# A fused attention and gated feed-forward kernel: cleared products first, other orders at both ends, last batch in halves

### Which function is being tuned?

```python
xn = layernorm(x)                                    # over the 128 features
xQK = xn @ QK
attn = softmax(xQK @ xn.T / sqrt(128))
s = (attn @ xn) @ VO
gate, up = xn @ (w_gate/127).T, xn @ (w_up/127).T    # int weights, hidden 384
g = silu((silu(gate) * up) @ (w_down/127).T)
out = x + s * g
```

### What was edited?

- VectorE clears a tile `warm` as its first work, and TensorE multiplies it by itself nine times into `gate_ps`, which is overwritten afterwards.
- The first gate and up products of batch 0 are made in two halves.
- The load of the down weights moves from ScalarE's queue to SyncE's.
- The first three steps of every engine get another order, and the last four, which came from `step` (the loop's order), are written out in an order of their own.
- The last batch is worked in halves from the product of the probabilities to the end, with banks of its own for each half; the product with VO goes to `score_ps`, no longer to `ffn_ps`.
- `reciprocal` outside the loop waits for all four tiles of the exponential.

The diff, cut to its core:

```diff
+        av_ps = [front_ps, gate_ps]
+        back_ps = [up_ps, front_ps]
+        down_ps = [ffn_ps, probsT_ps[0]]
...
             with eng.Fori(1, PAIRS - 1) as pair:
                 for p in range(2):
                     step(pair * 2 + p, pair, p)
-            for b in range(BATCHES - 2, BATCHES + 2):
-                step(b, b // 2, b % 2)
...
 # SyncE
+            sp.dma_start(wd_i[:, :], w_down_t.rearrange("(j p) d -> p j d", p=P)).then_inc(wd_loaded, 16)
+            sp.wait_ge(wu_loaded, 16)
...
 # TensorE
+            def gate_up_half(half):
+                if half == 0:
+                    pe.wait_ge(wg_ready, 1)
+                    pe.wait_ge(wu_ready, 1)
+                pe.wait_ge((xT_lo_half_ready, xT_lo_ready)[half], 1)
+                s = halves[half]
+                product(gate_ps[:, s], [(wg[:, :P], xT_hi[0][:, s]), (wg[:, :P], xT_lo[0][:, s])])
+                last = product(up_ps[:, s], [(wu[:, :P], xT_hi[0][:, s]), (wu[:, :P], xT_lo[0][:, s])])
...
+            def attend_half(half):
...
+                s, p = halves[half], (BATCHES - 1) % 2
+                for k in range(TILES):
+                    done = product(av_ps[half][:, :HALF], [(xv_hi[p][:, k, :], probsT_hi[p][:, k, s]),
+                                                           (xv_hi[p][:, k, :], probsT_lo[p][:, k, s]),
+                                                           (xv_lo[p][:, k, :], probsT_hi[p][:, k, s])],
+                                   start=k == 0, stop=k == TILES - 1)
...
+            def down_half(half, j):
...
+                done = product(down_ps[half][:, :HALF], [(wd[:, j, :], h_hi[p][j][:, s]), (wd[:, j, :], h_lo[p][j][:, s])],
+                               start=j == 0, stop=j == HT - 1)
...
+            def project_vo_half(half):
+                for i in (half, half + 2):
+                    pe.wait_ge(exp_done[i], BATCHES)
+                if half == 0:
+                    pe.wait_ge(av_lo_half_ready, 1)
+                else:
+                    pe.wait_ge(av_lo_ready, BATCHES)
+                s = halves[half]
+                product(score_ps[half][:, :HALF], [(vo_hi[:, :], av_hi[:, s]), (vo_hi[:, :], av_lo[:, s]),
+                                                   (vo_lo[:, :], av_hi[:, s])]).then_inc((attn_half_done, attn_done)[half], 1)
...
+            pe.wait_ge(warm_ready, 1)
+            for _ in range(9):
+                nc.tensor.matmul(gate_ps[:, :], warm[:, :P], warm[:, :], start=True, stop=True)
             pe.wait_ge(ident_ready, 1)
...
             project_q_half(0)
-            gate_up(0, 0, 0)
+            gate_up_half(0)
+            project_q_half(1)
+            gate_up_half(1)
+            scores(0, 0, 1)
             scores(0, 0, 0)
...
             run_steps(pe, step)
+            attend(LAST - 2, 1, 3)
+            scores(LAST - 1, 0, 3)
+            gate_up(LAST - 1, 0, 2)
+            down(LAST - 2, 1, 0)
+            turn_x(LAST, 1)
+            down(LAST - 2, 1, 1)
+            down(LAST - 2, 1, 2)
...
+            turn_probs(LAST, 3)
+            gate_up(LAST, 1, 2)
+            project_vo(LAST - 1)
+            turn_probs(LAST, 2)
+            attend_half(0)
+            turn_back(LAST - 1)
+            attend_half(1)
+            down_half(0, 0)
+            down_half(0, 1)
+            down_half(0, 2)
+            down_half(1, 0)
+            down_half(1, 1)
+            down_half(1, 2)
+            project_vo_half(0)
+            project_vo_half(1)
+            turn_back_half(0)
+            turn_back_half(1)
...
 # ScalarE, after the loop, the last lines
+            scale_rows(LAST - 1, 0)
+            av_part_half(0)
+            av_part_half(1)
+            tanh_ffn_half(0)
+            tanh_ffn_half(1)
...
 # VectorE
+            nc.vector.memset(warm[:, :].bitcast(F32), 0.0).then_inc(warm_ready, 1)
...
             run_steps(dve, step)
...
+            probsT_part(LAST, 1, 2)
+            av_part_half(0)
+            av_part_half(1)
+            gate_ffn_half(0)
+            times_attention_half(0)
+            gate_ffn_half(1)
+            reciprocal(LAST, 1)
+            times_attention_half(1)
+            final_half(0)
+            final_half(1)
```

More of the change, by code:

```diff
@@ L55, in gated_attention_kernel @@
         ident = sb("ident", [P, P])
+        warm = sb("warm", [P, T], F32R)
         eps = sb("eps", [P, TILES])
@@ L132, in gated_attention_kernel @@
         last_done = sem("last_done")
+        av_half_done, av_hi_half_ready, av_lo_half_ready = (
+            sem("av_half_done"), sem("av_hi_half_ready"), sem("av_lo_half_ready"))
+        down_half_done, tanh_f_half_done, gT_half_done = (
+            sem("down_half_done"), sem("tanh_f_half_done"), sem("gT_half_done"))
+        attn_half_done, sgT_half_done, back_half_done = (
+            sem("attn_half_done"), sem("sgT_half_done"), sem("back_half_done"))
+        LAST = BATCHES - 1
         x0_half_loaded = sem("x0_half_loaded")
@@ L299, in _ @@
             run_steps(pool, step)
+            xv_hi_part(LAST - 1, 0)
+            xv_lo_part(LAST - 2, 1)
+            h_part(LAST - 2, 1, 1)
+            h_part(LAST - 2, 1, 2)
+            centre(LAST, 1)
+            variance_plus_eps(LAST, 1)
+            inverse_deviation(LAST)
+            normalise(LAST, 1)
+            h_part(LAST - 1, 0, 0)
+            add_x(LAST - 3)
+            h_part(LAST - 1, 0, 1)
+            xv_lo_part(LAST - 1, 0)
+            xv_hi_part(LAST, 1)
+            h_part(LAST - 1, 0, 2)
+            xv_lo_part(LAST, 1)
+            h_part(LAST, 1, 0)
+            add_x(LAST - 2)
+            h_part(LAST, 1, 1)
+            h_part(LAST, 1, 2)
+            add_x(LAST - 1)
         @block.tensor
@@ L324, in turn_x_half @@
                 last.then_inc((xT_half_done, xT_done)[half], 1)
+            def gate_up_half(half):
[6 more added lines that the diff above has]
+                last = product(up_ps[:, s], [(wu[:, :P], xT_hi[0][:, s]), (wu[:, :P], xT_lo[0][:, s])])
+                if half == 1:
+                    last.then_inc(gate_up_done[0], 1)
             def project_q_half(half):
@@ L419, in turn_back @@
                 last.then_inc(back_done, 1)
+            def attend_half(half):
+                if half == 0:
+                    pe.wait_ge(xv_lo_ready, BATCHES)
+                    pe.wait_ge(av_lo_ready, BATCHES - 1)
+                else:
+                    pe.wait_ge(h_done[HT - 1], BATCHES)
+                for i in (2 * half, 2 * half + 1):
+                    pe.wait_ge(probsT_lo_ready[i], BATCHES)
+                s, p = halves[half], (BATCHES - 1) % 2
[4 more added lines that the diff above has]
+                                   start=k == 0, stop=k == TILES - 1)
+                done.then_inc((av_half_done, av_done)[half], 1)
@@ new lines, in down_half @@
+            def down_half(half, j):
+                if half == 0 and j == 0:
+                    pe.wait_ge(scaled_done, BATCHES - 1)
+                if half == 1 and j == 0:
+                    for i in (0, 2):
+                        pe.wait_ge(probsT_lo_ready[i], BATCHES)
+                pe.wait_ge(h_lo_ready[j], BATCHES)
+                s, p = halves[half], (BATCHES - 1) % 2
+                done = product(down_ps[half][:, :HALF], [(wd[:, j, :], h_hi[p][j][:, s]), (wd[:, j, :], h_lo[p][j][:, s])],
+                               start=j == 0, stop=j == HT - 1)
+                if j == HT - 1:
+                    done.then_inc((down_half_done, down_done)[half], 1)
@@ new lines, in turn_back_half @@
+            def turn_back_half(half):
+                if half == 0:
+                    pe.wait_ge(h_done[HT - 1], BATCHES)
+                    pe.wait_ge(sgT_half_done, 1)
+                else:
+                    pe.wait_ge(av_lo_half_ready, 1)
+                    pe.wait_ge(sgT_done, BATCHES)
+                for k in range(TILES // 2):
+                    i = 2 * half + k
+                    done = nc.tensor.transpose(back_ps[half][:, k * P:(k + 1) * P], sgT[:, i * P:(i + 1) * P], ident[:, :])
+                done.then_inc((back_half_done, back_done)[half], 1)
@@ L465, in _ @@
             project_q_half(0)
-            gate_up(0, 0, 0)
+            gate_up_half(0)
+            project_q_half(1)
+            gate_up_half(1)
+            scores(0, 0, 1)
             scores(0, 0, 0)
-            project_q_half(1)
-            scores(0, 0, 1)
+            turn_x(1, 1)
+            turn_probs(0, 1)
+            scores(0, 0, 3)
             gate_up(0, 0, 1)
-            turn_x(1, 1)
+            project_q(1, 1)
             scores(0, 0, 2)
             turn_probs(0, 0)
-            scores(0, 0, 3)
+            turn_probs(0, 3)
             gate_up(0, 0, 2)
             down(0, 0, 0)
-            turn_probs(0, 1)
-            project_q(1, 1)
+            turn_probs(0, 2)
+            scores(1, 1, 0)
+            scores(1, 1, 1)
             down(0, 0, 1)
             gate_up(1, 1, 0)
[L481 to L486, removed]
```

(251 more changed lines are left out.)

27 lines of the change are left out of this document (9 added, 18 removed).

### What did one profiled run look like?

One profiled execution on the slowest core, in us unless ns is written; L12 is line 12 of the kernel. 1 busy time (PEld: TensorE's weight loads), 2 busy tenths in 40 slices (PEclk: granted clock), 3 DMA queues, 4 the chain that ended last, 5 costly groups with the idle time before them and its releaser, 6 DMA issues.

```text
span 238.7 us, 4120 instructions
## 1 busy us (share of the span) xinstructions
PE 225.5 (94%) x1155; PEld 183.2 (77%) x1155; DVE 210.4 (88%) x462; ACT 183.1 (77%) x420; POOL 166.7 (70%) x166
## 2 busy tenths in 40 slices
PE   0999999999999999999999999999999999999872
PEld 0677777888888888888888888888888888888651
DVE  3799898998989899898989999898989989897833
ACT  3487787969698797969789796969979696987830
POOL 3396908859685877949686895958688696855540
PEclk9999999999999999999999999999999999999998
DMA  6500000101201030100301030100301010011011
GB/s 185 167 33 0 1 4 0 44 4 47 85 0 44 0 132 0 44 0 18 114 0 44 0 116 16 44 0 0 132 0 44 0 44 0 3 45 44 0 44 44
DMA packets 5879, 9.19 MB, mean 39 GB/s; under 512 B 624, under 2 KB 2032, under 8 KB 5872
## 3 DMA queue, kind: packets, MB, share of 16 engines
q1 hardware_dynamic: 5040, 8.52, 10.4%
q10 hardware_dynamic: 832, 0.59, 0.8%
HBM read 4.92 MB, written 4.19 MB: 38 GB/s over the span
## 4 chain that ended last, share of the span: by engine, by line
PE 93%; DVE 4%; DMA 1%; issue 0%; ACT 0%; DVEq 0%
PE front_ps L307 23%; PE score_ps L307 19%; PE ffn_ps L307 14%; PE probsT_ps L362 11%; PE gate_ps L307 10%; PE up_ps L307 9%; PE ffn_ps L418 3%; PE front_ps L317 3%; DMA x_all<-in_x 1%; DVE sgT L744 1%; PE probsT_ps L307 1%; DVE gT L739 1%; DVE probsT_lo L717 1%; DVE stats L754 0%; DVE x_all L902 0%
## 5 line engine op out<-in xcount | busy, mean ns | idle before, releaser
L259 POOL TENSOR_TENSOR h_lo<-h,h_hi 128x512 fp32r<-128x512 f32 x48 | 61.4, 1295 | 44.1 <-ACT h_hi L533 44.0
L722 DVE TENSOR_REDUCE neg_max<-score_ps 128x1 f32<-128x512 f32 x64 | 43.3, 680 | 3.0 <-PE score_ps L307 3.0
L548 ACT ACTIVATE probs<-score_ps,neg_max 128x512 f32<-128x512 f32 x64 | 44.3, 705 | 0.7 <-DVE neg_max L722 0.7
L717 DVE TENSOR_TENSOR probsT_lo<-probsT_ps,probsT_hi 128x512 fp32r<-128x512 f32 x64 | 43.3, 679 | 0.0
L559 ACT ACTIVATE tanh_g<-gate_ps 128x512 f32<-128x512 f32 x48 | 29.0, 604 | 14.3 <-PE up_ps L307 14.2
L553 ACT ACTIVATE probsT_hi<-probsT_ps 128x512 fp32r<-128x512 f32 x64 | 38.7, 604 | 0.5 <-PE probsT_ps L362 0.5
L362 PE MATMUL probsT_ps<-ident,probs 128*128 128x128 f32 x256 | 38.3, 272 | 0.0
L362 PEld LDWEIGHTS probsT_ps<-ident,probs 128*128 128x128 f32 x256 | 31.3, 141 | 7.0 <-ACT probs L548 0.4
L728 DVE SCALAR_TENSOR_TENSOR act_g<-tanh_g,gate_ps 128x512 f32<-128x512 f32 x48 | 32.8, 684 | 3.1 <-ACT tanh_g L559 2.5
L543 ACT ACTIVATE scaled<-ffn_ps,recip 128x128 f32<-128x128 f32 x60 | 17.2, 370 | 22.9 <-PE ffn_ps L418 22.9
L735 DVE TENSOR_TENSOR h<-up_ps,act_g 128x512 f32<-128x512 f32 x48 | 32.8, 684 | 0.6
(11 more groups left out here) (89 smaller groups left out, 512.2 us busy)
## 6 DMA issues: line engine op xcount, KB each, us to landing
x_all<-in_x SPq DMA_DIRECT2D x15, 256.0 KB, 2.7
out_dram<-x_all SPq DMA_DIRECT2D x15, 256.0 KB, 2.0
out_dram<-x_all SPq DMA_DIRECT2D x2, 128.0 KB, 1.7
wg_i<-in_w_gate_t SPq DMA_DIRECT2D x1, 192.0 KB, 3.0
wu_i<-in_w_up_t ACTq DMA_DIRECT2D x1, 192.0 KB, 5.9
wd_i<-in_w_down_t ACTq DMA_DIRECT2D x1, 192.0 KB, 5.9
x_all<-in_x ACTq DMA_DIRECT2D x1, 128.0 KB, 2.8
x_all<-in_x SPq DMA_DIRECT2D x1, 128.0 KB, 2.6
```

The costliest lines, as they stand in the source:

```text
L259: nc.gpsimd.tensor_tensor(h_lo[p][j][:, :], h[j][:, :], h_hi[p][j][:, :].bitcast(F32), ALU.subtract).then_inc(h_lo_ready[j], 1)
L548: nc.scalar.activation(probs[i][:, :], score_ps[i % 2][:, :], ACT.Exp, bias=neg_max[p][:, i:i + 1], accum_out=row_sum[p][:, i:i + 1]).then ...
L717: nc.vector.tensor_tensor(probsT_lo[p][:, :, s], probsT_ps[i % 2][:, :].rearrange("p (k t) -> p k t", k=TILES), probsT_hi[p][:, :, s].bitc ...
L722: nc.vector.tensor_reduce(neg_max[p][:, i:i + 1], score_ps[i % 2][:, :], AX.X, ALU.max, negate=True).then_inc(max_done[i], 1)
```

### How fast was the old version?

| | before |
|---|---|
| time, median of 3 | 241.31 us |
| profiled execution: its own time | 240.99 us |
| profiled execution: span of the profile | 238.7 us |
| TensorE busy | 225.5 us (94%) |
| VectorE busy | 210.4 us (88%) |
| ScalarE busy | 183.1 us (77%) |
| GpSimd busy | 166.7 us (70%) |
| chain of work that ended last | TensorE 93%, VectorE 4%, DMA 1% |

### Faster or slower?

Change in run time: -1.7%.

The changed kernel takes 237.46 us (median of 5 runs, 236.10 to 237.70), the kernel before 241.65 us beside it (median of 5): ratio 0.9829, 95% interval 0.9802 to 0.9856. That is 4.2 us or 1.7% less, clear of noise; 4.5 us were forecast.

What follows compares the result with a forecast made beforehand. TensorE sets the time in the unchanged loop, so only the ends can give: front 1.2, end 1.2 and 2.1, together 4.5 us, from 241.3 to about 236.8 us; 8 times in 10 between 235.0 and 239.6 us.

Steps and rivals of the forecast that it cites:

- The end behind the last down product: Last batch after its down product: halves and no wait for gT cut 5.0 us of serial work to about 2.9 us.
- The end ahead of it: Second-to-last batch: new order and separate bank remove most of TensorE's 1.15 us wait for gT, giving 1.2 us.
- the new order and the bank remove the wait: Second-to-last batch: new order and separate bank for the product with VO remove most of the 1.15 us wait for gT.
- The front: Start of the kernel: cleared products use up TensorE's slow time, about 1.8 us, during input loading; 1.2 us counted.
- its strongest rival: Both ends: cleared products stop too early, the last four steps' order adds waits; near 242 us, chance of slower 0.04.
- VectorE as a limit of the front: From 12 to 20 us VectorE is busy 7.68 of 8.00 us, so faster TensorE waits; 1.2 of 1.8 us counted.

### Why was the prediction right, and where it was not?

**The sum.** 236.8 us were forecast, within 235.0 to 239.6 us; 237.46 us were measured, against 241.65 us before. Of the 4.2 us the end gave about 3.3 us (37.05 us from a mark inside the loop to the end of the span before, 33.79 us after), which leaves about 0.9 us for the front. A run bears this out: without the nine products, with all else changed, the kernel took 238.08 us against 241.33 us before, 3.25 us less, and the mark stood where it was before.

**The main cause** is the division of the last batch into halves, with a bank of its own for the product with VO. With all else changed and only the last batch left whole, in the banks of before, the kernel took 241.46 us against 241.02 us before: no gain (ratio 1.0005, 0.9977 to 1.0034). In the profiled executions the parts are: 1.49 us from halving the attention product, 1.06 us from the separate bank, 1.07 us from the halves behind the down product; the new order without them cost 0.41 us. The halves in the old order of the last steps were not run, so whether they need the new order is not shown.

**The end behind the last down product: right, in size and in mechanism.** Forecast was that 5.0 us of serial work become 2.9 us, since half passes of VectorE take 0.42 us, the first half runs behind the second half's products, and the product with VO need not wait for gT. Measured from the end of the down product to the last addition: 5.04 us before, 2.89 us after.

**The end ahead of it: right in size, wrong in cause.** Forecast were 1.2 us, from the new order of the last four steps and the separate bank, which would remove a wait of 1.15 us for gT. Measured from a mark inside the loop to the last down product: 29.84 us before, 28.76 us after, so 1.08 us. The bank had no part in this: the second-to-last batch's product with VO still goes to the old bank, and with the last batch's product with VO put back in that bank, and all behind the attention product whole, the stretch was still 28.75 us. The order by itself gives nothing there either. It does remove that wait; with the attention product of the last batch whole, TensorE then waited 0.51 us for sgT and 0.69 us before the attention product, whose last low part of the probabilities came at 225.79 us, and the stretch was 30.25 us. The half product needs the first half of the probabilities alone, and its work fills this hole: with it alone in halves the stretch is the 28.75 us just named. The step that failed is "the new order and the bank remove the wait": the order moved it, and the halves, which the prediction counted for the last stretch only, filled it. That 1.2 us came out all the same is luck.

**The front: 1.2 us forecast, about 0.6 to 1.0 us in the typical execution.** The forecast said that the cleared products use up TensorE's slow time while the input loads, and that the new order of the first steps may help. The profiled execution bears out the size: the mark inside the loop came 1.34 us earlier (200.31 against 201.65 us). It needs the cleared products: without them the mark was at 201.78 us, with products of 256 columns 0.21 us apart and not 0.12 us. Whether it needs the new order of the first steps as well is not shown: the products alone in the old order gave 241.04 us (ratio 0.9981), but in that profile the clock had fallen again. And the profiled execution of the changed kernel was the shortest of five (span 234.1 against 235.4 to 235.7 us). Without the nine products the kernel took 238.08 us, with them 237.46 us; by the ratios to the kernel before on each chip, 0.9870 and 0.9829, it is 1.0 us, and the two intervals just overlap.

**Why the front pays only in part.** The forecast named the loss as its strongest rival: the cleared products stop too early and the clock is slow again when real work arrives. That happens, in some executions. The last of the nine ends at about 5.7 us, and then TensorE is busy only in part until about 8.2 us. In two of the five profiles with these nine products the granted clock, up by then, fell to 0.50, the lower level of 1.2 GHz, between 8.3 and 8.8 us, and was back at about 12 us; the mark inside the loop was then at 201.64 and 201.96 us, no earlier than before. With 13 products, three of them in the gaps, all six executions had spans of 233.8 to 234.3 us, and the time was 235.98 us, ratio 0.9786 (0.9761 to 0.9811). Only the number and place of the cleared products differ in the code, which points to them, and so to the clock, as the source of the spread. It is not proved. The two kernels were not timed side by side, and the intervals of their ratios overlap a little; the four longer executions have no trace, and their mean granted clocks (0.990 to 1.000) do not tell, since the profile without cleared products, slow at its front, reads 1.000 too. The stores are the other candidate: in one profile with nine products and a fast front the row of the last two stores was 1.96 us long, not 0.86 us, and the span about 1.1 us longer for it. The Trainium skill, "TensorE: Matmul & The Clock Gate", section "What's actually happening", says that the number of slow products differs between runs of one kernel; the runs with nine products agree: the same code at the front was fast from 7.9 us on in one profile and slow from 8.3 to 11.6 us in another, although TensorE was busy 0.95 and 0.92 of the 2.10 us before 8.0 us.

**VectorE as a limit of the front: not seen.** The forecast counted 1.8 us for the slow products and took off 0.6 us, since VectorE was busy 7.68 of 8.00 us from 12 to 20 us and a faster TensorE would wait for it. In the new order that loss did not come. With the nine products in place and the fast front, the first product of the scores came 1.48 us earlier than without them (9.62 against 11.10 us), and the mark inside the loop still 1.47 us earlier (200.31 against 201.78 us); with 13 products it was 1.34 and 1.27 us. VectorE was as full as before, 7.65 of 8.00 us. So in this order the slow time was worth 1.3 to 1.5 us rather than 1.8, and nearly all of it survived: two errors cancelled in the forecast's 1.2 us. Whether VectorE would take its share in the old order stays open.

### What carries over to other kernels?

In the last batch of this pipelined kernel nothing was left to fill the waits, so halves paid there twice: each pass is shorter, and work can start on the half of its input that is ready. Look for a bank shared by two products that could otherwise overlap, too. When cleared products are to raise TensorE's clock, one fast profile does not show that the clock stays up until dense work begins: compare the spans of all executions. Here nine products, all at the start, gave one short execution of five, and 13, three of them in the later gaps, gave six of six. A new order that removes one wait should be checked for the next wait behind it before a gain is put down to it.

### What did the runs show of the hardware?

- With nothing but the nine products added to the kernel before, the granted clock fell from 1.00 to 0.50 although no gap of TensorE between 5.6 and 8.4 us was longer than 0.6 us; it was busy 1.47 of 2.50 us in the stretch before. Products of 512 columns then started 0.43 us apart again, not 0.23 us.
- In the kernel before, the granted clock of the profile reads 1.00 in its first 11.5 us, while neighbouring products of 512 columns start 0.43 us apart (9.43 and 9.86 us). There, the distance of neighbours tells the pace, not the granted clock. The Trainium skill, "TensorE: Matmul & The Clock Gate", section "Wait — 56ns, not 53.3ns?", gives 426.7 ns from start to start for 512 columns at the slow level, and the trace agrees (0.43 us); for the fast level it gives 215.7 ns, where these traces have 0.23 us. The stage in the kernel before, in busy time by engine, with the granted clock as the third figure from the end:

```profile
8.40:11.50 3.10, 3.10 (x8) 2.48 (x8) 2.43 (x14) 1.38 (x4) 1.54 (x3) 1.00 0.59 167
```
